# Two edits to a four-layer fused kernel: the second layer's second batch prepared inside the recurrent layer, and VectorE weighting the third attention's last two tiles

## The chip, the core and the metric

The kernel runs on one core of a Trainium2 chip. A core has TensorE (matmuls, with a weight load that overlaps them), VectorE, ScalarE, GpSimd and SyncE, each with its own instruction queue; the engines meet only at semaphores. The metric is the device time of one execution in microseconds (us), given as the median of the runs.

## The reference, cut to what is touched

Eight batches of 56 queries (width 128) go through four layers. Each layer is a cross-attention over a context of 1500 rows and a feed-forward part, both with a residual. The change touches the recurrent feed-forward part of the first layer, the second layer's attention and the third layer's attention:

```python
x = x + _L0_ffn_ref(_layernorm(x), ...)          # recurrent: 8 steps, one per batch
x = x + _L1_xattn_ref(_layernorm(x), ctx_1024, ctx_1024, mask, ...)
x = x + _L1_ffn_ref(...)                         # mixture of experts
x = x + _L2_xattn_ref(_layernorm(x), ctx_1024, ctx_1024, Wq, Wk)

def _L0_ffn_ref(...):
    def step(c, xt):
        ft = sigmoid(xt @ wf.T + c @ uf.T + bf)
        it = sigmoid(xt @ wi.T + c @ ui.T + bi)
        gt = tanh(xt @ wc.T + c @ uc.T + bc)
        return ft * c + it * gt, None

def _L1_xattn_ref(...):
    k = split_heads(input_k @ w_k)               # keys and values: the context alone
    v = split_heads(input_v @ w_v)
    attn = softmax(where(mask == 0, NEG, q @ k.T / sqrt(8)))

def _L2_xattn_ref(...):                          # 16 heads of 8, no value matrix
    scores = einsum(q, k) * SCALE
    cutoff = top_k(scores, 32)[..., -1:]
    w = softmax(where(scores >= cutoff, scores, -inf))
    e = einsum(w, v)
```

The keys and values of the second layer depend on the context and the weights, not on x.

## The kernel before

Every engine's program is written out by hand: the order of the Python calls is the order in its queue, and semaphores name each count that is waited for. Nothing is scheduled by a compiler.

**First and second attention** (`rows_pe`, `rows_act`, `rows_dve`). A batch has 8 tiles of two heads (112 rows x 1500 scores). TensorE turns the exponentials of tile k (L830), multiplies the last third of tile k-1 with the values (L848), makes the scores of tile k+3 (L814) and does at most two "items" of the next batch: `kt` n is a third of the keys (one matmul of 500 columns, L776), `v` n is a quarter of the values (three matmuls of 128 columns, L781), `zt` and `y` end the batch before. `SLOTS` is the table that puts them in the steps; for the second layer seven steps of a batch carry one `kt` or `v` of the batch after it. They go through PSUM bank 3; VectorE takes `kt` out (L1940), ScalarE takes `v` out (L1479). GpSimd builds the masked queries of batch b+2 (L536) and, in the second layer, normalises the context in NAT for later use (L551, L553).

**Prologue of the second layer.** Batch 0 of the second layer has nothing before it, so its seven pieces (`kt` 0 to 2, `v` 0 to 3) are made by `rows_pe(1, start="early")`: four ahead of the recurrent layer and three in its steps. `prologue_bank` gives each a PSUM bank; its TensorE part waits until that bank's last user is out (`after`, a count of `prep_out1`).

**The recurrent layer.** Each step t is a ring through three engines: TensorE adds the cell's product to the gates (L1296, three matmuls), ScalarE makes three gates (L1778 to L1780), VectorE makes the new cell (L2311 to L2314), and TensorE starts again. In between TensorE does what step t+1 needs of x (L1288), in every second step an output product (L1303), and then a `value_piece` (steps 0 to 2) or a matmul whose result nobody reads (L1308). ScalarE's evacuation of the piece stands behind the gates of its own step and ahead of those of the next. Behind the last step `ln_pe(2, XN, 6)` runs six more unread matmuls (L745) while VectorE normalises.

**Third attention** (`top_pe`, `top_act`, `top_dve`, GpSimd's `weights`). 56 tiles of 128 rows x 1500 scores, g = 0 to 55. VectorE's step g ends the search for the 32nd largest score of tile g (`limit`, L2237), interleaved with the first part of the search of tile g+1. ScalarE writes E = exp(scores - max) (L1699) into a single buffer, so E of tile g waits for P of tile g-1. GpSimd's `weights` makes P = (SC >= limit) (L660) and P = P * E (L664). TensorE turns P (L1154) and multiplies it with the values (L1166); ScalarE copies the sums out (OU2, L1708). `fold_weights` (L1111, L1112) multiplies weights of the fourth layer for the head pair with the batch's number; it writes bank 3, which `add_heads` (L1199) uses too.

**The end of the third attention.** Behind tile 55 TensorE does: turn three weight matrices (L1102), fold (L1111, L1112), `add_groups` (L1190, needs OU2), wait for ScalarE to have saved the fold, `add_heads` (L1199). ScalarE copies out W3T, OU2 (L1708), OR (L1713) and the fold (L1667, L1668). VectorE needs OR for three small operations (L2252 to L2261), whose result is `add_heads`' operand.

## Time and profile before

| | us |
|---|---|
| median of three runs | 1951.28 |
| runs, lowest to highest | 1949.75 to 1956.28 |
| the profiled execution | 1952.64 |
| its span from first to last instruction | 1950.7 |

| engine | busy us | share of the span |
|---|---|---|
| TensorE, matmuls | 1658.2 | 85% |
| VectorE | 1366.4 | 70% |
| ScalarE | 1032.9 | 53% |
| GpSimd | 717.0 | 37% |

The stages by time: first attention to 356, recurrent layer 356 to 389, second attention 390 to 689, its experts to 758, third attention 768 to 1436, its experts to 1487, fourth layer to the end. A stage's shares differ much from those of the table: in the second attention TensorE is busy nearly all the time, in the third VectorE is. In rows of a timeline the first column is the start, the second the length from the first to the last end of what the row merges; "x6" counts instructions, of which a float32 matmul has two. The bracket says how long the engine was idle before it and whose result ended that.

### The profile page before, as it was taken

How to read it: one execution, taken by the hardware profiler on the slowest of the kernel's cores; microseconds unless marked ns; L12 is line 12 of the kernel's file. 1: busy time of each engine (PE TensorE's matmuls, PEld its weight loads, DVE VectorE, ACT ScalarE, POOL GpSimd, SP SyncE). 2: the span in 40 equal slices, each digit the busy share in tenths (PEclk: the TensorE clock that was granted, in tenths of full speed). 3: DMA queues.
4: the chain of work that ended last, by engine and by line, in shares of the span. 5: the costliest groups of instructions: out<-in, count | busy, mean ns of one | idle time of the engine just before them, and what ended most of it. 6: DMA issues, size and time to landing. Idle time of an engine off the chain costs nothing.

```text
span 1950.7 us, 33260 instructions
## 1 busy us (share of the span) xinstructions
PE 1658.2 (85%) x11364; PEld 965.2 (49%) x11364; DVE 1366.4 (70%) x2319; ACT 1032.9 (53%) x1529; POOL 717.0 (37%) x337
## 2 busy tenths in 40 slices
PE   5999999899999998667767776777689999999997
PEld 3666666656666665334333343333355345444444
DVE  3666666356556523999999998999922877776764
ACT  3556666466666642555545554555444655555542
POOL 3000040053352201676666766666622322222221
PEclk8999999999999988778787887888879999999998
DMA  3100123011111101101101011010000000000000
GB/s 105 49 33 32 45 92 92 17 48 73 56 63 66 51 1 52 32 5 34 38 1 37 4 33 29 9 37 4 18 1 11 22 17 16 16 16 16 0 0 5
DMA packets 20726, 62.18 MB, mean 32 GB/s; under 512 B 3423, under 2 KB 10640, under 8 KB 20628
## 3 DMA queue, kind: packets, MB, share of 16 engines
q1 hardware_dynamic: 17604, 53.50, 8.1%
q0 software_dynamic: 3024, 7.47, 1.4%
q8 instruction: 50, 0.82, 0.2%
q14 instruction: 48, 0.39, 0.1%
HBM read 48.45 MB, written 12.52 MB: 31 GB/s over the span
## 4 chain that ended last, share of the span: by engine, by line
PE 62%; issue 14%; DVE 13%; ACT 5%; POOL 2%; DMA 2%; DVEq 1%; SPq 1%; ACTq 0%; POOLq 0%
PE TR L830 9%; PE PS L955 8%; PE PS L814 7%; PE PS L1140 5%; DVE m L2173 4%; PE PO L848 4%; PE PM L982 4%; PE PO L982 4%; PE PS L781 3%; PE TR L1343 2%; PE PS L1334 2%; DVE VV L2177 2%; PE PS L776 2%; DVE ACC L2177 2%; DMA CT<-ctx_transposed 2%
## 5 line engine op out<-in xcount | busy, mean ns | idle before, releaser
L1140 PE MATMUL PS<-KTT,QP 128*128 128x500 f32 x336 | 245.4, 890 | 143.7 <-ACT ST L1686 123.7
L660 POOL TENSOR_SCALAR ST<-ST,limit 128x1500 f32<-128x1500 f32 x56 | 227.8, 4068 | 215.4 <-DVE limit L2237 215.4
L1140 PEld LDWEIGHTS PS<-KTT,QP 128*128 128x128 f32 x336 | 91.4, 287 | 267.5 <-issue 150.4
L830 PE MATMUL TR<-ident,ST 112*125 112x112 f32 x1536 | 220.8, 280 | 1.6 <-issue 0.9
L830 PEld LDWEIGHTS TR<-ident,ST 112*125 112x125 f32 x1536 | 192.6, 190 | 59.3 <-issue 57.4
L1508 ACT ACTIVATE ST<-TR 125x448 f32<-125x448 f32 x256 | 138.9, 543 | 149.2 <-PE TR L830 149.2
L2173 DVE MAX8 m<-VV 128x8 f32<-128x750 f32 x224 | 202.8, 926 | 0.0
L1499 ACT ACTIVATE ST<-ST,least_r 112x1500 f32<-112x1500 f32 x128 | 196.7, 1537 | 5.4 <-DVE least_r L1907 5.4
L1593 ACT ACTIVATE ST<-PS 125x448 f32<-125x448 f32 (+1 forms) x208 | 112.5, 543 | 156.6 <-PE PS L955 156.3
L664 POOL TENSOR_TENSOR ST<-ST 128x1500 f32<-128x1500 f32 x56 | 188.7, 3370 | 15.6 <-POOL ST L660 15.6
L536 POOL TENSOR_TENSOR QP<-ACC,hm 128x672 f32<-128x672 f32 x16 | 20.8, 1307 | 457.7 <-PE PS L814 354.6
L955 PE MATMUL PS<-QP,KTT 128*125 128x448 f32 (+1 forms) x416 | 170.3, 545 | 4.8 <-ACT ST L1593 4.3
L1907 DVE CUSTOM_DVE_ANT_1 ST<-PS,none 112x1500 f32<-112x1500 f32 x64 | 110.1, 1721 | 68.5 <-PE PS L814 67.3
L1907 DVE CUSTOM_DVE_ANT_0 ST<-PS,MM 112x1500 f32<-112x1500 f32 x64 | 110.1, 1721 | 67.8 <-PE PS L814 67.8
L718 POOL TENSOR_TENSOR mats<-ST 125x1792 f32<-125x1792 f32 x16 | 65.8, 4111 | 247.4 <-ACT ST L1598 247.4
L814 PE MATMUL PS<-KTT,QP 32*112 32x500 f32 x768 | 142.7, 630 | 3.2 <-DVE least_r L1907 2.3
L1919 DVE COPY ST<-TR 125x448 f32<-125x448 f32 x128 | 79.8, 624 | 87.4 <-PE TR L830 86.2
L1677 ACT ACTIVATE SUB<-PS 128x750 f32<-128x750 f32 x56 | 44.6, 797 | 161.1 <-PE PS L1140 161.1
L2177 DVE MATCH_REPLACE8 VV<-m,VV 128x750 f32<-128x750 f32 x140 | 128.9, 924 | 0.0
L848 PE MATMUL PO<-ST,VV 125*17 125x112 f32 x3072 | 123.5, 263 | 0.0
L1154 PEld LDWEIGHTS TR<-ident,ST 128*125 128x125 f32 x672 | 94.5, 203 | 54.1 <-issue 41.8
L1686 ACT ACTIVATE ST<-PS 128x1500 f32<-128x1500 f32 x56 | 79.5, 1420 | 78.1 <-DVE VV L2209 78.1
(343 smaller groups left out, 3077.1 us busy)
## 6 DMA issues: line engine op xcount, KB each, us to landing
NAT<-in_ctx SPq DMA_DIRECT2D x20, 750.0 KB
CT<-ctx_transposed SPq DMA_DIRECT2D x12, 750.0 KB, 10.6
ctx_transposed<-CT SPq DMA_DIRECT2D x8, 750.0 KB, 3.3
ctx_normal<-NAT SPq DMA_DIRECT2D x8, 750.0 KB
NAT<-ctx_normal SPq DMA_DIRECT2D x8, 750.0 KB
big<-in_L_ffn_W POOLq DMA_DIRECT2D x2, 2048.0 KB, 12.9
ST<-in_ctx SPq DMA_DIRECT2D x4, 750.0 KB
ST<-ctx_transposed SPq DMA_DIRECT2D x4, 750.0 KB, 4.6
```

The costliest lines, as they stand in the source:

```text
L660: pool.tensor_scalar(P[:, k % 2, :], SC[:, k % 2, :], limit[:, k % 2:k % 2 + 1], None, ALU.is_ge).then_inc(S("reached"), 1)
L664: pool.tensor_tensor(P[:, k % 2, :], P[:, k % 2, :], E[:, :], ALU.mult).then_inc(S("p_ready2"), 1)
L814: mm = pe.matmul(PS[0:PAIR, n, 0:500], QP[rows_, par, at:at + PAIR], KTT[rows_, par, n * 500:(n + 1) * 500], start=True, stop=True)
L830: mm = pe.transpose(TR[0:CK, (k + r) % 2, m * PAIR:(m + 1) * PAIR], RP[0:PAIR, k % RING, c * CK:(c + 1) * CK], ident[0:PAIR, 0:PAIR])
L848: mm = pe.matmul(PO[QUAD * m:QUAD * m + VW, 0:PAIR], VP[0:CK, par, 4 * r + m, j, :], PR[0:CK, k % 2, 4 * r + m, :], start=(r == 0), stop=( ...
L955: pe.matmul(o, KTT[:, par, c * CK:c * CK + size(c)], QP[:, par, half * UNIT:(half + 1) * UNIT], start=True, stop=True).then_inc(made, 1)
L982: mm = pe.matmul(o[:, 0:UNIT], V3[0:size(c), par, c, :], SU[0:size(c), up, c, :], start=(c == 0), stop=(c == chunks - 1))
L1140: mm = pe.matmul(PS[:, n, 0:500], QP[:, par, 128 * j:128 * j + 128], KTT[:, par, n * 500:(n + 1) * 500], start=True, stop=True)
L1499: act.activation(RP[0:PAIR, k % RING, :], RP[0:PAIR, k % RING, :], ACT.Exp, scale=-1.0, bias=least_r[:, k % RING:k % RING + 1]).then_inc(S ...
L1907: dve.tensor_tensor_reduce(out=RP[0:PAIR, k % RING, :].rearrange("p (n x) -> p n x", n=ROLLS), in0=PS[0:PAIR, 0:ROLLS, 0:500], in1=mask, s ...
L2173: return mark(dve.max(into[:, 8 * r:8 * r + 8], of))
L2177: return mark(dve.match_replace(out=of, in_to_replace=found[:, 8 * r:8 * r + 8], in_values=of, imm_value=LOWEST))
```

## The change

1. `Items.at` gives no item for batch 0 of the second layer. Its seven steps lose their `kt` or `v`.
2. The prologue of the second layer has 14 pieces: seven of batch 0, then the same seven of batch 1. Four come ahead of the recurrent layer, one in each of its eight steps (`kt` 0, 1, 2 and `v` 0, 1 of batch 1 in steps 3 to 7, where the unread matmuls were), and the last two behind it. These two replace two of the six unread matmuls, and ScalarE takes them out between `std_act(2)` and `turned_act(2)`.
3. GpSimd's `weights` stops at tile 53. For tiles 54 and 55 VectorE does one `scalar_tensor_tensor`, (SC >= limit) * E, right behind the tile's `limit`.
4. The last `fold_weights` comes behind the last `add_groups`, in PSUM bank 2, and TensorE no longer waits for `w3_saved` ahead of the last `add_heads`.

```diff
     def at(self, b, j, half):
 
+        if self.layer == 1 and isinstance(b, int) and b == 0:
+            return None
         what = self.slots.get((j, half))
...
-            at = (((0, 1, 2, 3, 0, 1, 3, 4, 5, 3), (0, 1, 2, 3, 2, 3, 2)))[layer][p]
+            at = (((0, 1, 2, 3, 0, 1, 3, 4, 5, 3), (0, 1, 2, 3, 2, 3, 2, 3, 5, 2, 3, 5, 2, 3)))[layer][p]
...
-            for k in range(NT, 2 * NT):
+            for k in range(NT, 2 * NT - 2):
                 weights(NB // 2 - 1, k)
...
-                fill(waiting, PS[:, 3, 0:T] if k in (2, 4, 6) else None)
+                fill(waiting, PS[:, 1, 0:T] if k == 2 else PS[:, 3, 0:T] if k in (4, 6) else None)
...
-                    prepare(prologue_bank(layer, p), 0, 0, 0, items.prep[p], after)
+                    n = len(items.prep)
+                    prepare(prologue_bank(layer, p), p // n, p // n, 0, items.prep[p % n], after)
...
-                    return lambda t: piece(4 + t, 3 + t)
+                    return lambda t: piece(4 + t, (3, 4, 5, 6, 0, 7, 8, 9, 10, 11)[t])
...
-                fold_weights(NB - 1)
                 add_groups(NB // 2 - 1, 2 * NT - 1)
-                pe.wait_ge(S("w3_saved"), NB)
+                fold_weights(NB - 1, 2)
                 add_heads(NB - 1, HQ)
...
-                if t < 3:
-                    value_piece(t)
-                else:
-                    pe.matmul(PS[:, 3, 0:2 * PAIR], ident[:, :], ones[:, 0:1].to_broadcast([128, 2 * PAIR]),
-                              start=True, stop=True)
+                value_piece(t)
...
-            ln_pe(2, XN, 6)
+            value_piece(NB)
+            value_piece(NB + 1)
+            ln_pe(2, XN, 4)
...
-                if t < 3:
-                    piece(4 + t)
+                piece(4 + t)
...
-            ln_act(2)
+            std_act(2)
+            piece(4 + NB)
+            piece(5 + NB)
+            turned_act(2)
...
                         dve.tensor_reduce(limit[:, at:at + 1], least[:, :], X_AX, ALU.max)\
                            .then_inc(S("cut_ready"), 1)
+                        if isinstance(g, int) and g >= TILES - 2:
+                            dve.wait_ge(S("cut_ready"), g + 1)
+                            dve.wait_ge(S("e_ready"), g + 1)
+                            dve.wait_ge(S("tr_ready2"), 3 * (g - 1) + TR_PRIME)
+                            if g == TILES - 2:
+                                dve.wait_ge(S("p_ready2"), g + PRIME)
+                            dve.scalar_tensor_tensor(P[:, at, :], SC[:, at, :], limit[:, at:at + 1], E[:, :],
+                                                     ALU.is_ge, ALU.mult).then_inc(S("p_ready2"), 1)
```

TensorE's queue in the recurrent layer, steps 3 to 5, before (L1296 the cell's product, L1288 the next step's input, L1303 the output product, L1308 the unread matmul):

```order
381 L1296 MATMUL PS<-cst,mats 128x56 x3
382 L1288 MATMUL PS<-XNT,mats 128x56 x3
383 L1308 MATMUL PS<-ones,ident 128x224
384 L1296 MATMUL PS<-cst,mats 128x56 x3
385 L1288 MATMUL PS<-XNT,mats 128x56 x3
386 L1303 MATMUL TR<-mats,XNT 120x128
387 L1308 MATMUL PS<-ones,ident 128x224
388 L1296 MATMUL PS<-cst,mats 128x56 x3
389 L1288 MATMUL PS<-XNT,mats 128x56 x3
390 L1308 MATMUL PS<-ones,ident 128x224
```

The same steps and the end of the layer in the changed kernel (its lines are three further down; L779 makes a `kt`, L784 a `v`, L748 is the unread matmul):

```order
381 L1299 MATMUL PS<-cst,mats 128x56 x3
382 L1291 MATMUL PS<-XNT,mats 128x56 x3
383 L779 MATMUL PS<-ST,mats 128x500
384 L1299 MATMUL PS<-cst,mats 128x56 x3
385 L1291 MATMUL PS<-XNT,mats 128x56 x3
386 L1306 MATMUL TR<-mats,XNT 120x128
387 L779 MATMUL TR<-ST,mats 128x500
388 L1299 MATMUL PS<-cst,mats 128x56 x3
...
398 L1311 MATMUL PO<-mats,last_cell 120x128
399 L784 MATMUL PS<-mats,ST 125x128 x6
400 L748 MATMUL PS<-ones,ident 128x448 x4
```

A `kt` of 500 columns stands where an unread matmul of 224 stood, ahead of the cell's product of the next step.

VectorE's queue at the last two `limit`s, before (MAX and MATCH_REPLACE are the search of tile 55):

```order
1030 L2237 TENSOR_REDUCE limit<-least 128x1
1031 L2177 MATCH_REPLACE ACC<-m,ACC 128x750
...
1039 L2225 TENSOR_TENSOR least<-m 128x17
1040 L2237 TENSOR_REDUCE limit<-least 128x1
1041 L2271 TENSOR_TENSOR X<-PS,X 56x128
```

And in the changed kernel:

```order
1027 L2241 TENSOR_REDUCE limit<-least 128x1
1028 L2249 SCALAR_TENSOR_TENSOR ST<-ST,limit 128x1500
1029 L2181 MATCH_REPLACE ACC<-m,ACC 128x750
...
1037 L2229 TENSOR_TENSOR least<-m 128x17
1038 L2241 TENSOR_REDUCE limit<-least 128x1
1039 L2249 SCALAR_TENSOR_TENSOR ST<-ST,limit 128x1500
1040 L2283 TENSOR_TENSOR X<-PS,X 56x128
```

The first new operation stands ahead of the rest of tile 55's search, the second directly behind the last `limit`.

TensorE's queue behind tile 55, before (L1102 turns weights, L1111 and L1112 fold, L1190 is `add_groups`, L1199 `add_heads`):

```order
1101 L1102 MATMUL PS<-ident,ST 128x128 x3
1102 L1111 MATMUL PS<-ST 128x128
...
1105 L1112 MATMUL PS<-ST 128x128
1106 L1190 MATMUL PM<-stack,LT 128x27
1107 L1199 MATMUL PS<-ZS,same 56x32 x7
```

And in the changed kernel, with four lines added to each number:

```order
1095 L1106 MATMUL PS<-ident,ST 128x128 x3
1096 L1194 MATMUL PM<-stack,LT 128x27
1097 L1115 MATMUL PS<-ST 128x128
...
1100 L1116 MATMUL PS<-ST 128x128
1101 L1203 MATMUL PS<-ZS,same 56x32 x7
```

`add_groups` has moved ahead of the four folding matmuls.

## Rows read from the trace of the kernel before

**Rows 1.** Timeline, recurrent layer: start, length, engine, line, operation, idle before.

```profile
358.12 0.59 ACT L1476 ACTIVATE KTT<-PS 128x500 f32<-128x500 f32 x1
...
371.13 0.22 DVE L2311 TENSOR_TENSOR gtmp<-gates,cst 128x56 f32<-128x56 f32 x1 [2.17 <-ACT gates L1780]
...
374.14 0.88 PE L1296 MATMUL PS<-cst,mats 128*128 128x56 f32 x6 [0.38 <-DVE cst L2314]
...
375.06 0.31 ACT L1778 ACTIVATE gates<-PS,col 128x56 f32<-128x56 f32 x1 [1.66 <-PE PS L1296]
...
375.80 0.55 PE L1308 MATMUL PS<-ones,ident 128*128 128x224 f32 x2
...
376.51 0.88 PE L1296 MATMUL PS<-cst,mats 128*128 128x56 f32 x6 [0.17 <-DVE cst L2314]
```

**Rows 2.** Windows: span, busy by engine, granted clock (1.00 is full), DMA share, GB/s.

```profile
376.00:384.00 8.00, 6.59 (x45) 5.07 (x44) 2.15 (x12) 2.12 (x9) 0.00 (x0) 1.00 0.01 2
...
1434.00:1436.00 2.00, 1.49 (x14) 1.38 (x14) 0.37 (x2) 1.28 (x1) 0.00 (x0) 0.50 0.05 12
```

**Rows 3.** Timeline of TensorE, second attention, batch 0 (steps with items).

```profile
405.65 1.10 PE L814 MATMUL PS<-KTT,QP 32*112 32x500 f32 x6 [0.18 <-DVE least_r L1907]
...
406.68 1.10 PE L776 MATMUL PS<-ST,mats 128*128 128x500 f32 x2
...
407.62 0.59 PE L830 MATMUL TR<-ident,ST 112*125 112x112 f32 x4
...
436.21 1.10 PE L814 MATMUL PS<-KTT,QP 32*112 32x500 f32 x6
```

**Rows 4.** Timeline of TensorE, second attention, last batch, steps without items.

```profile
654.33 1.10 PE L814 MATMUL PS<-KTT,QP 32*112 32x500 f32 x6
...
668.98 1.10 PE L814 MATMUL PS<-KTT,QP 32*112 32x500 f32 x6
```

**Rows 5.** Timeline of GpSimd, second attention.

```profile
460.90 1.31 POOL L536 TENSOR_TENSOR QP<-ACC,hm 128x672 f32<-128x672 f32 x1 [20.88 <-PE PS L814]
```

**Rows 6.** Timeline of the third attention's last two tiles, 54 and 55.

```profile
1406.09 1.55 ACT L1699 ACTIVATE ST<-ST,nb 128x1500 f32<-128x1500 f32 x1
...
1408.13 0.17 DVE L2237 TENSOR_REDUCE limit<-least 128x1 f32<-128x17 f32 x1
...
1416.33 0.17 DVE L2237 TENSOR_REDUCE limit<-least 128x1 f32<-128x17 f32 x1
...
1421.05 3.34 POOL L664 TENSOR_TENSOR ST<-ST 128x1500 f32<-128x1500 f32 x1 [0.28 <-POOL ST L660]
...
1424.45 2.07 PE L1154 MATMUL TR<-ident,ST 128*125 128x128 f32 x8 [2.81 <-POOL ST L664]
```

**Rows 7.** VectorE by line: two-input operations; the L2043 row is min/median/max ns.

```profile
L2043 DVE TENSOR_TENSOR ACC<-ACC,ST x64: 1091/1093/4696, 1511.0 to 1892.9; 125x896 f32<-125x896 f32 x64
...
L2048 DVE TENSOR_TENSOR ACC<-ACC 125x448 f32<-125x448 f32 x16 | 10.0, 625 | 0.5
...
L2368 DVE SCALAR_TENSOR_TENSOR X<-TR,gt,X 120x128 f32<-120x128 f32 x64 | 18.1, 344 | 63.9 <-PE TR L1343 63.9
```

**Rows 8.** Timeline behind tile 55: OU2, fold, `add_groups`, heads' weighting, `add_heads`.

```profile
1430.36 0.27 ACT L1708 ACTIVATE LT<-PO 128x128 f32<-128x128 f32 x1
...
1430.52 0.49 PE L1111 MATMUL PS<-ST 64*128 64x128 f32 x2 [0.58 <-ACT ST L1740]
...
1432.40 0.62 PE L1190 MATMUL PM<-stack,LT 128*128 128x27 f32 x2
...
1433.93 0.39 DVE L2261 TENSOR_TENSOR ZS<-OR,rdm 128x224 f32<-128x224 f32 x1
...
1434.42 1.49 PE L1199 MATMUL PS<-ZS,same 128*56 128x32 f32 x14 [1.40 <-ACT big L1668]
```

**Rows 9.** Timeline of the layer norm behind the third attention.

```profile
1438.14 1.12 DVE L1874 TENSOR_SCALAR XN<-X,mv,rstd 120x128 f32<-120x128 f32 x4
...
1440.94 0.96 PE L752 MATMUL PM<-ident,XN 120*128 120x120 f32 x4
```

More of the change, by code:

```diff
@@ L66, in __init__ @@
     def __init__(self, layer):
+        self.layer = layer
         self.order = [SLOTS[layer][at] for at in sorted(SLOTS[layer])]
@@ L1103, in turn_weights, with fold_weights @@
                     mm.then_inc(S("w3_turned"), 1)
-                def fold_weights(b):
+                def fold_weights(b, bank=3):
                     pe.wait_ge(S("w3_out"), b + 1)
@@ L1110, in fold_weights @@
                         of = slice(a * DH3, (a + 1) * DH3)
-                        pe.matmul(PS[:, 3, a * D:(a + 1) * D], W3T[of, 0, :], W3T[of, 1, :], start=True, stop=True)
-                        pe.matmul(PS[:, 3, (2 + a) * D:(3 + a) * D], W3T[of, 2, :], W3o[of, :],
+                        pe.matmul(PS[:, bank, a * D:(a + 1) * D], W3T[of, 0, :], W3T[of, 1, :], start=True, stop=True)
+                        pe.matmul(PS[:, bank, (2 + a) * D:(3 + a) * D], W3T[of, 2, :], W3o[of, :],
                                   start=True, stop=True).then_inc(S(("w3_half", "w3_folded")[a]), 1)
@@ L1531, in piece @@
                 def piece(p):
-                    evacuate(prologue_bank(layer, p), 0, 0, items.prep[p], p)
+                    n = len(items.prep)
+                    evacuate(prologue_bank(layer, p), p // n, p // n, items.prep[p % n], p)
                 if start == "early":
@@ L1662, in keys_out, with folded_out @@
                        .then_inc(S("k_ready2"), 1)
-                def folded_out(b):
+                def folded_out(b, bank=3):
                     act.wait_ge(S("w3_folded"), b + 1 + PRIME)
-                    act.activation(G3[:, bass.ds(2 * b, 2), :], PS[:, 3, 0:2 * D], ACT.Copy)
-                    act.activation(M3[:, bass.ds(2 * b, 2), :], PS[:, 3, 2 * D:4 * D], ACT.Copy)\
+                    act.activation(G3[:, bass.ds(2 * b, 2), :], PS[:, bank, 0:2 * D], ACT.Copy)
+                    act.activation(M3[:, bass.ds(2 * b, 2), :], PS[:, bank, 2 * D:4 * D], ACT.Copy)\
                        .then_inc(S("w3_saved"), 1)
@@ L1761, in top_act @@
                 heads_out(NB - 1)
-                folded_out(NB - 1)
+                folded_out(NB - 1, 2)
             act.wait_ge(S("const"), 1)
```

## The prediction

> **What bounds the kernel now.** The change works in three places, and each has another bound, so I read the timeline of each place first and the shares of the page last.
>
> In the second attention TensorE is the bound. Its score matmuls start at 405.65 in step 0 and at 436.21 in step 7 of batch 0 [rows 3], seven steps in 30.56 us, with hardly an idle time shown; the steps of the last batch that carry no item start at 654.33 and, four steps later, at 668.98 [rows 4], 3.66 us each. The difference between 4.37 and 3.66 is the item.
>
> In the recurrent layer a chain is the bound, not an engine: a step lasts from one cell product at 374.14 to the next at 376.51, 2.37 us [rows 1]. In it TensorE has a gap that the unread matmul fills, and ScalarE sits idle for 1.66 us ahead of its gates [rows 1].
>
> At the end of the third attention VectorE's search sets `limit`, and then GpSimd is alone on the path: from the last `limit`, ready at 1416.33 + 0.17 = 1416.50, to the first turn of tile 55 on TensorE at 1424.45 [rows 6] pass 7.95 us in which no other engine does anything that the end waits for. Behind tile 55 comes a short ladder of TensorE, ScalarE and VectorE up to `add_heads` at 1434.42 [rows 8].
>
> **Part 1: batch 0 of the second attention without items.** What goes from the path is 30.56 us less seven steps of 3.66 us (25.62), so 4.9 us. Could another engine become the bound in several bare steps in a row? The four bare steps of the last batch already run at 3.66 us each back to back [rows 4]; there VectorE and ScalarE have the same work per tile as batch 0 will have. GpSimd's queries for batch 3 come at 460.90 after it had been idle for 20.88 us waiting for TensorE's scores [rows 5]; a batch that ends 5 us earlier takes that from its idle time. The three `kt` copies leave VectorE and the four `v` copies leave ScalarE, which gains nothing there, since both wait for TensorE. The next load of transposed context (SyncE waits for batch 1's values) may start earlier and runs beside another load that only GpSimd waits for, with the same slack. I take 4.9 us, bounds 4.5 to 5.2.
>
> **Part 2: the seven pieces in the recurrent layer.** A `kt` takes TensorE 406.68 to 407.62, 0.94 us, until the next matmul starts [rows 3]. The unread matmul of 224 columns that it replaces starts at 375.80 and ends at 376.35 (0.55 us), with the next cell product at 376.51 [rows 1]. In an odd step the gap begins 0.2 us earlier, for lack of the output product, so `kt` 0 and `kt` 2 just fit. In step 4, `kt` 1 would start some 0.1 us ahead of the shown row, at 375.7, and hold TensorE to 376.64, against 376.51: 0.13 us late. The `v` pieces are shorter, and steps 1 to 3 show that such pieces fit: they are of the same kind as those of steps 0 to 2. On ScalarE a copy of 500 columns takes 0.59 us [rows 1] and has the 1.66 us of idle time; the piece is ready some 0.2 us after TensorE ends it, so it ends at about the time at which the gates want to start, 377.42 in that step. One thing I can't explain: in step 2 VectorE starts at 371.13 after an idle time of 2.17 us [rows 1], 0.40 us later than in the other steps. If the copy ahead of the gates does this and not chance, five more steps could pay it, 2.0 us. The two pieces behind the last step replace two unread matmuls on TensorE and are copied while ScalarE waits for the layer norm. I take +0.2 us; bounds 0 and +2.2.
>
> **Part 3: tiles 54 and 55 on VectorE.** The duration of the new operation is in no row. The nearest are additions with both inputs in SBUF: 448 elements take 0.625 us and 896 take 1.093 [rows 7], so 1.045 ns for each element more, and 1500 take 1.093 + 604 x 1.045 / 1000 = 1.72 us. The `scalar_tensor_tensor` of 128 elements takes 0.344 us [rows 7], and by the same line a two-input operation of 128 takes 0.29; that is 0.05 more. I take 1.78 us. The lower bound is 1.72. As the upper bound the longest of the additions took 4.696 us [rows 7], but then GpSimd was at work, and here it has nothing to do behind tile 53. So the upper bound that I use is half the rate, 3.35 us (below).
>
> Tile 54: `limit` is ready at 1408.30 and its exponentials at 1406.09 + 1.55 = 1407.64 [rows 6]. So the operation waits for nothing; its slack is 0.66 us. P is ready at about 1410.1. What is queued behind it is the rest of tile 55's search, which is back to back up to the last `limit`, so that moves by 1.78 + 0.1 for the semaphore, to 1418.38. Tile 55's exponentials only want P of tile 54 and ScalarE, both free from 1411 on: ready at about 1412.3, long before. P of tile 55 is ready at 1418.43 + 1.78 = 1420.21, and TensorE starts 0.06 later, at 1420.27 and not 1424.45: 4.2 us. Tile 54 on TensorE, which now starts at about 1410.4, is over by 1415 or so and not in the way.
>
> **Part 4: groups ahead of folding.** OU2 is ready at 1430.63; TensorE has started to fold at 1430.52 and reaches `add_groups` at 1432.40 [rows 8]. From its end at 1433.02 the heads take to 1433.93 + 0.39 = 1434.32, that is 1.30 us, and `add_heads` starts at 1434.42 [rows 8]. In the new order `add_groups` starts at 1430.7 and ends at 1431.2 (its 0.62 us partly overlaps), the heads are ready at 1432.5, and TensorE folds from 1431.2 for 1.9 us (1430.52 to 1432.40) to 1433.1. `add_heads` then waits for TensorE itself: 1433.1 and not 1434.42, 1.3 us. Bounds 0.9 (each fold at the slower clock) and 1.8 (the heads are last). The wait for `w3_saved` goes too; it would now be the last, by some 0.8 us, were bank 2 not used. ScalarE's saving of the fold moves behind OR and beside `add_heads`, where the next thing that ScalarE does waits for the layer norm anyway.
>
> **Sum.** 4.9 - 0.2 + 4.2 + 1.3 = 10.2 us off the profiled execution's 1952.64: 1942.4. The median of the runs, 1951.28, is 1.36 lower, and the three runs lie within 6.5 us. Forecast for the median: 1941.1 us.
>
> **Rivals.**
>
> *Half rate.* The new operation reads two float32 tiles from SBUF, and the trace has no `scalar_tensor_tensor` that does: the one of L2368 reads one input from PSUM. If it moved one element in two of the additions' element times, it would take 1500 x 1.045 x 2 / 1000 + 0.2 = 3.35 us. Each of the two stands on the path, so 2 x 1.57 = 3.1 us come back, and part 3 gives 1.1 us. Time 1944.2. For it speaks only that no row excludes it; against it, that the additions of [rows 7] read both inputs from SBUF at the full rate. Chance 0.2. The Trainium skill, "Vector Engine (DVE) Microarchitecture Reference", section "Points that are easy to get wrong", states this very thing: such an operation with two non-bf16 inputs in SBUF halves its throughput. By that rule this rival would be the forecast; the rows show neither.
>
> *The copies lengthen the ring.* If the 0.40 us of step 2 comes with every piece whose copy stands between two steps' gates, part 2 costs 2.2 us: 1943.1. Against it: steps 0 and 1 have a copy too, and step 1 has the plain 2.37 us. Chance 0.1.
>
> *TensorE keeps its clock in the tail.* At 1434 to 1436 the granted clock is 0.50, 1.2 GHz [rows 2], and the unread matmuls behind `add_heads` run until 1440.94, although the layer norm is ready at 1438.14 + 1.12 = 1439.26 [rows 9]. In the changed kernel the idle time of 1.40 us ahead of `add_heads` [rows 8] is nearly gone. If the clock were at 2.4 GHz from tile 55 on, the turn of 2.07 us [rows 6] would halve (1.0), `add_heads` too (0.7), and the 1.6 us behind the norm would go: 3.3 us, 1937.8. Against it: TensorE is still idle for some 5 us ahead of tile 55, and an idle time of that size is what stood ahead of 0.50 before. Chance 0.12.
>
> *The second attention starts at the slow clock.* This is the one way to the other side. The unread matmuls keep TensorE going at a granted 1.00 through the recurrent layer [rows 2]; four of six remain behind it, the rest are pieces that wait for copies. Should the clock fall to 1.2 GHz there and stay down, a TensorE-bound step of 3.66 us would take nearly twice that, 3 us or more on top. It decides from the fourth slow tile on (10.2 / 3), and all eight of batch 0 would give 24 us: 1965. Against it: the pieces take TensorE longer than the matmuls that they replace, and nothing new waits. Chance 0.03.
>
> *The change does not reach the end.* If loads or GpSimd's normalising gate the batches once TensorE is ahead, 4.9 us are lost: 1946.0. The idle time of 20.88 us speaks against it. Chance 0.05.
>
> **How the numbers follow.** The forecast has 0.5, the rivals 0.5 together. The half rate and the ring can meet (1946); tail clock and forecast can meet (1938). With the spread of a median of three, about 2 us, the range 1936.5 to 1946.5 leaves out some 2 in 10. A measurement of this kernel can tell about 0.3%, 5.9 us, from no change. Faster by more than that is every time under 1945.4: the forecast, the tail clock, and most of the half rate and of the ring, 0.82. Within 0.3%: the rest of these and the loss of part 1, 0.15. Slower: 0.03.
>
> **What would show it.** In the profile after: score matmuls of the second attention's batch 0 at 3.66 us from the first on; recurrent steps of 2.37 us with one of 2.5; the two new VectorE operations at 1.8 us each (3.3 at half rate), the last `limit` 10.1 us behind the one before it (8.2 before), and the first turn of tile 55 at 1.9 us behind it (7.95 before); `add_heads` 2.5 us behind OU2's end (3.8 before). The prediction is wrong if a recurrent step with a `kt` takes 2.8 us, if batch 0 waits for a load, or if the new operation waits for exponentials.

## The result, and the profile after

| | before | after |
| --- | --- | --- |
| median, us | 1952.42 (5 runs, 1949.75 to 1956.28) | 1935.04 (5 runs, 1933.2 to 1939.5) |
| profiled execution, its span, us | 1952.64, 1950.7 | 1935.04, 1932.9 |

The ratio is 0.9916, 95% interval 0.9900 to 0.9931: 17.4 us less, where 10.2 were forecast. The time lies 1.5 us under the range. So the first question is not whether the edits did what they should, but where the other 7 us are.

The edits, in the order of the prediction. Score matmuls of the second attention's batch 0, TensorE's timeline of the changed kernel ([rows 3] before):

```profile
400.31 1.10 PE L817 MATMUL PS<-KTT,QP 32*112 32x500 f32 x6 [0.18 <-DVE least_r L1911]
...
403.84 1.10 PE L817 MATMUL PS<-KTT,QP 32*112 32x500 f32 x6
...
425.72 1.10 PE L817 MATMUL PS<-KTT,QP 32*112 32x500 f32 x6
```

Seven steps in 25.41 us, 3.63 each; before they took 30.56. That is 5.15 us. Three steps of the recurrent layer on TensorE, and one `kt` copy on ScalarE ([rows 1] before):

```profile
368.81 0.88 PE L1299 MATMUL PS<-cst,mats 128*128 128x56 f32 x6
...
370.46 1.00 PE L779 MATMUL TR<-ST,mats 128*128 128x500 f32 x2
371.30 0.77 PE L1299 MATMUL PS<-cst,mats 128*128 128x56 f32 x6
...
373.56 0.88 PE L1299 MATMUL PS<-cst,mats 128*128 128x56 f32 x6
```
```profile
371.50 0.59 ACT L1477 ACTIVATE KTT<-TR 128x500 f32<-128x500 f32 x1 [1.08 <-PE TR L779]
372.11 0.31 ACT L1780 ACTIVATE gates<-PS,col 128x56 f32<-128x56 f32 x1
```

The step with `kt` 1 takes 2.49 us (368.81 to 371.30), the next 2.26, and from one layer norm to the next the layer takes 28.22 us for 28.21 before. The tail ([rows 6, 8] before), VectorE first, then TensorE:

```profile
1389.86 1.78 DVE L2249 SCALAR_TENSOR_TENSOR ST<-ST,limit 128x1500 f32<-128x1500 f32 x1
...
1399.62 0.17 DVE L2241 TENSOR_REDUCE limit<-least 128x1 f32<-128x17 f32 x1
1399.83 1.78 DVE L2249 SCALAR_TENSOR_TENSOR ST<-ST,limit 128x1500 f32<-128x1500 f32 x1
```
```profile
1401.66 2.07 PE L1158 MATMUL TR<-ident,ST 128*125 128x128 f32 x8 [4.30 <-DVE ST L2249]
...
1408.06 0.40 PE L1194 MATMUL PM<-stack,LT 128*128 128x27 f32 x2 [0.75 <-ACT LT L1710]
1408.39 0.48 PE L1115 MATMUL PS<-ST 64*128 64x128 f32 x2
...
1410.37 1.51 PE L1203 MATMUL PS<-ZS,same 128*56 128x32 f32 x14
...
1416.43 0.57 PE L755 MATMUL PM<-ident,XN 120*128 120x120 f32 x4
```

The new operation takes 1.78 us, the last `limit` starts 9.97 us behind the one before it, and the first turn of tile 55 starts 1.87 us behind the last `limit`'s end; from the limit of tile 54 to that turn pass 12.01 us for 16.32. `add_heads` starts 2.37 us behind the end of OU2 (ScalarE's copy of the sums), where 3.79 stood.

Then I cut both traces at events that both have. Each column is the length of a stretch; the second pair is from a second profiled execution of either kernel (e1 and e5 below):

| stretch, us | before | after | before, again | after, again |
| --- | --- | --- | --- | --- |
| start to the first turn of layer 0 | 42.74 | 38.35 | 40.24 | 40.18 |
| to the norm ahead of the recurrent layer | 318.37 | 317.43 | 319.11 | 318.70 |
| recurrent layer, norm to norm | 28.21 | 28.22 | 29.09 | 28.24 |
| to the norm behind the second attention | 305.08 | 298.90 | 304.84 | 299.24 |
| to the first limit of the third attention | 92.66 | 92.73 | 92.59 | 90.58 |
| loop: to the limit of tile 54 | 621.07 | 614.02 | 620.93 | 614.91 |
| to the first turn of tile 55 | 16.32 | 12.01 | 16.31 | 12.01 |
| to the norm behind the third attention | 16.49 | 14.77 | 16.49 | 16.00 |
| to the end | 509.76 | 516.47 | 509.80 | 514.24 |

Three rows are not the change's code at all: the start (4.4 us, gone in the second pair), the loop of the third attention (6 to 7 us less in both pairs) and the end (4.4 to 6.7 us more in both). The row of the second attention has 5.6 to 6.2 us less, where the edit was forecast to give 4.9.

### The profile page after: what moved, and what is told of

It is laid out like the page before. It is cut to its first block, busy times and chain, and to the rows that moved or that the text cites. A ratio compares the mean times of both kernels' runs of the same rounds, so it can differ in the third digit from the quotient of the medians.

```text
span 1932.9 us, 33225 instructions
## 1 busy us (share of the span) xinstructions
PE 1647.5 (85%) x11350; PEld 959.9 (50%) x11350; DVE 1368.8 (71%) x2318; ACT 1033.3 (53%) x1532; POOL 701.1 (36%) x333
## 4 chain that ended last, share of the span: by engine, by line
PE 62%; issue 14%; DVE 13%; ACT 5%; DMA 2%; DVEq 1%; POOL 1%; SPq 1%; ACTq 0%; POOLq 0%
PE TR L833 9%; PE PS L959 8%; PE PS L817 7%; PE PS L1144 5%; DVE m L2177 5%; PE PO L851 4%; PE PM L986 4%; PE PO L986 4%; PE PS L784 2%; PE TR L1344 2%; PE PS L1335 2%; DVE VV L2181 2%; DVE ACC L2181 2%; PE PS L779 2%; DMA CT<-ctx_transposed 2%
## 5 line engine op out<-in xcount | busy, mean ns | idle before, releaser
L1144 PE MATMUL PS<-KTT,QP 128*128 128x500 f32 x336 | 239.8, 872 | 137.2 <-ACT ST L1688 116.9
L663 POOL TENSOR_SCALAR ST<-ST,limit 128x1500 f32<-128x1500 f32 x54 | 219.5, 4065 | 204.1 <-DVE limit L2241 204.1
L1144 PEld LDWEIGHTS PS<-KTT,QP 128*128 128x128 f32 x336 | 90.6, 285 | 259.6 <-issue 148.9
L667 POOL TENSOR_TENSOR ST<-ST 128x1500 f32<-128x1500 f32 x54 | 181.9, 3369 | 15.1 <-POOL ST L663 15.1
L1911 DVE CUSTOM_DVE_ANT_0 ST<-PS,MM 112x1500 f32<-112x1500 f32 x64 | 110.1, 1720 | 68.0 <-PE PS L817 66.5
L1911 DVE CUSTOM_DVE_ANT_1 ST<-PS,none 112x1500 f32<-112x1500 f32 x64 | 110.1, 1720 | 63.7 <-PE PS L817 62.5
L1736 ACT ACTIVATE ST<-TR 125x512 f32<-125x512 f32 x168 | 94.2, 598 | 49.3 <-PE TR L1158 49.2
```

What stands on the lines that cost most here:

```text
L663: pool.tensor_scalar(P[:, k % 2, :], SC[:, k % 2, :], limit[:, k % 2:k % 2 + 1], None, ALU.is_ge).then_inc(S("reached"), 1)
L667: pool.tensor_tensor(P[:, k % 2, :], P[:, k % 2, :], E[:, :], ALU.mult).then_inc(S("p_ready2"), 1)
L1144: mm = pe.matmul(PS[:, n, 0:500], QP[:, par, 128 * j:128 * j + 128], KTT[:, par, n * 500:(n + 1) * 500], start=True, stop=True)
L1911: dve.tensor_tensor_reduce(out=RP[0:PAIR, k % RING, :].rearrange("p (n x) -> p n x", n=ROLLS), in0=PS[0:PAIR, 0:ROLLS, 0:500], in1=mask, s ...
```

## Experiments

Each was compared with the kernel before on the same chip; its own medians there lay between 1951.4 and 1956.1 us.

**e1, e2, e3, e4: the same kernel, and the parts one by one.** e2 has parts 1 and 2 of the change alone, e3 part 3, e4 part 4, each its own hunks of the diff above.

> The kernel before, unchanged, once more. The two traces differ by 5.3 us in the first 360 us (granted clock 0.50 at 40 to 45 us before, 1.00 after) and by 7.0 us in the third attention's loop, both in code that the change does not touch. Theory A (these are differences between executions, not of the change): this trace ends the first 360 us or the loop of the third attention (from the first limit to the limit of tile 54, 621.1 us before, 614.0 after) at another time than the first trace of the same kernel, by several us. Theory B (the change sets them, through the times at which the stages begin): first turn at 42.7, first cell product at 362.3, loop of 621 us again, each within 1 us. Median 1951 to 1953 in both.

> Parts 1 and 2 alone (second attention's batch 0 bare, seven pieces in the recurrent layer); tiles 54 and 55 and the fold as before. By the edits alone 4.9 to 5.1 us less than before: about 1947. If the 5 us earlier start of the third attention is what its loop gains 7 us by, the loop falls from 621 to 614 us here too, and the time is about 1940. The start of the kernel: first turn at 42.7 if chance or code position has no part in it.

> Part 3 alone: tiles 54 and 55 weighted by VectorE. By the edit alone 4.3 us less: about 1948. The new operation 1.78 us each; last limit 10.0 us behind the one before; first turn of tile 55 1.9 us behind it. The loop of the third attention stays at 621 us if only an earlier start of it shortens it; it falls to 614 if the difference lies in how the code is laid out or in chance.

> Part 4 alone: the groups ahead of the fold, in bank 2. By the edit alone 1.4 us less in the wait ahead of add_heads (2.4 us behind OU2 for 3.8) and at most 0.5 more behind it: about 1950.5. All ahead of it as before: loop 621 us, first turn 42.7.

| | ratio to before | 95% | loop, us |
| --- | --- | --- | --- |
| e1, before again | 1.0006 | 0.9993 to 1.0019 | 620.93 |
| e2, parts 1 and 2 | 0.9932 | 0.9911 to 0.9953 | 614.87 |
| e3, part 3 | 0.9981 | 0.9972 to 0.9991 | 621.12 |
| e4, part 4 | 0.9999 | 0.9988 to 1.0010 | 620.92 |

Part 3 gives 3.7 us. Part 4 gives nothing that can be measured, though its `add_heads` starts 2.52 us behind OU2 as wanted; the interval, 2.3 us less to 2.0 more, does not exclude the 1.3 us that were forecast. Parts 1 and 2 give 13.3 us, not 4.7. Together 17: the parts add up, and the surplus sits with the pieces. The loop is the sharper measure: so far 620.9 to 621.1 us in four executions with the old second attention, 614.0 and 614.9 in two with the new one. The start is chance: 40.2, 40.7, 40.5 and 43.2 us to the first turn in e1 to e4.

**e5, e6, e7, e8: is it the time at which the loop begins?** e5 is the changed kernel once more. e6 and e7 put a delay into the kernel before and e8 into the changed one: an unread ScalarE operation in the layer norm ahead of the third attention. The edit of e6 and e8 (2600 columns in e7):

```diff
+                if k == 4:
+                    act.activation(shift[:, 0:1200], ones[:, 0:1].to_broadcast([128, 1200]), ACT.Copy)
                 act.activation(XNT...
```

> The changed kernel, unchanged, once more. So far four kernels with the old second attention had a loop of the third attention (first limit to the limit of tile 54) of 620.9 to 621.1 us, and two with the new one 614.0 and 614.9. Theory B (the change sets the phase between the loop and the changes of TensorE's granted clock): 614.0 within 1 us again. Theory A (chance of one execution): some other value, 621 among them. The stretch from the norm behind the third attention to the end: 516.5 us if it belongs to the kernel, 509.8 to 514.3 if not.

> The kernel before with one ScalarE activation of 1200 columns (about 1.2 us, result unread) in the chain between the first feed-forward part and the third attention. By that work alone 1.2 us more: about 1955. Theory B: the loop of the third attention leaves 621.0 us, by 1 to 7 us in either direction, though nothing in it is changed. Rival (the loop gets its 614 us from something else that the pieces change, such as loads or the layout of the code): 621.0 within 0.3 us, as in four kernels so far.

> The same with 2600 columns, about 2.4 us later. By that work alone about 1956. Theory B: a loop other than 621.0 us, and other than with the shorter delay. Rival: 621.0 within 0.3 us.

> The changed kernel with the same activation of 1200 columns at the same place. By that work alone 1.2 us more than the changed kernel: about 1936.5. Theory B: the loop leaves 614.0 us, perhaps back to 621. Rival: 614.0 within 1 us.

The ratios are 0.9913 (0.9896 to 0.9930), 0.9998, 1.0008 and 0.9921; the loops 614.91, 620.30, 618.65 and 616.71 us. The delays arrive at the first limit as 0.5, 2.4 and 1.3 us. So a shift does change the loop, by 0.7 and 2.4 us less in the kernel before and by 1.8 to 2.7 more in the changed one (one execution each; without a shift, repeats differ by 0.2 and 0.9 us), but it never carries one kernel over to the other. Theory B, that the change sets the phase between the loop and the changes of the granted clock, is a part of it and not the whole. Comparing the tiles showed why: under all shifts tiles 13, 27 and 41 take 11.05 to 11.08 us in the kernels with the old second attention and 10.70 to 10.80 in the new ones, tiles 21 and 35 14.7 to 15.2 and 13.7 to 14.0. That is 3 us, and it does not move.

**e9, e10, e11, e12: hold the clock up in the loop.** Where the score matmuls start behind an idle time of TensorE, six of them take twice as long: 5.37 us in the first row below, 2.68 in the last. Changed kernel (second execution), then the kernel with five unread matmuls per tile, the same tile on TensorE's timeline:

```profile
952.96 5.37 PE L1144 MATMUL PS<-KTT,QP 128*128 128x500 f32 x6 [2.18 <-ACT ST L1688]
```
```profile
951.69 4.04 PE L748 MATMUL TR<-ones,ident 128*128 128x448 f32 x10
955.57 2.68 PE L1144 MATMUL PS<-KTT,QP 128*128 128x500 f32 x6
```

The edit of e9, e10 (5 for 8) and, on the kernel before, e11; and that of e12:

```diff
                     if j == NT - 1:
                         turn_weights(b)
+                    if not (isinstance(g, int) and g == TILES - 1):
+                        fill(8)
```
```diff
                     if j in (1, 2, 3) and not (isinstance(b, int) and b == NB - 1):
+                        if j == 1:
+                            fill(2)
                         keys(i, k // NT + 1, j - 1)
...
+                    if not (isinstance(g, int) and g == TILES - 1):
+                        fill((4, 0, 0, 0, 4, 0, 5)[j])
```

> The changed kernel with eight unread matmuls of 448 columns behind each tile of the third attention but the last, where TensorE is idle for 3 to 5 us and its granted clock falls to 0.50. Theory (tiles of more than 10.7 us are score matmuls at the slow clock: 5.37 us for six at 0.50, 2.6 at 1.00): the clock stays at or near 1.00, the tiles that take 11 to 14 us fall toward 10.7, and the loop from 614 us to 580 to 600; time 1905 to 1925. Rival (those tiles are long for another reason, VectorE's own work or loads): the loop stays within 5 us of 614, or the unread matmuls delay the scores and it grows.

> The same with five unread matmuls per tile (about 1.9 us at the fast clock, half of the idle time). Theory: part of the gain, a loop of 590 to 614 us, since a shorter idle time is left and the clock falls in fewer tiles. Rival: 614 us within 5 us.

> The kernel before with the eight unread matmuls per tile. If the change's extra 6.5 us in the loop come through the granted clock alone, they vanish once the clock stays up in both: the loop is the same in this kernel and in the changed one with eight unread matmuls within 1 us, and the two differ by what the edits and the other stretches give, 11 to 14 us. If the pieces shorten the loop in another way, this loop is 6 us longer than the other.

> The changed kernel with unread matmuls only where the profile of the run with five per tile shows a gain: in each batch five behind its tile 6, four behind its tiles 0 and 4, and two ahead of the wait for the next batch's load in its tile 1; none behind tiles 1, 2, 3 and 5. Theory: the tiles third in their batch of score order (12.0 to 12.7 us) come to 10.9 as with five everywhere, and the ones behind them stay at 12.5 and do not become 15.4: a loop of 600 to 606 us, time 1922 to 1932. Rival: the load that the tile behind waits for takes back what the scores gain, loop 612 or more, time within 3 us of the changed kernel.

| | ratio to before | 95% | loop, us |
| --- | --- | --- | --- |
| e9, after, 8 per tile | 1.0425 | 1.0408 to 1.0443 | 705.98 |
| e10, after, 5 per tile | 0.9927 | 0.9909 to 0.9944 | 620.11 |
| e11, before, 8 per tile | 1.0472 | 1.0442 to 1.0503 | 706.65 |
| e12, after, at chosen tiles | 0.9850 | 0.9817 to 0.9882 | 600.55 |

My expectation for e9's loop was more than 100 us too low: I took an unread matmul for 0.4 us at full clock. The trace counts each one as two (x16 for eight), and it takes 0.79 us, so eight take 6.3 us:

```profile
887.32 6.31 PE L748 MATMUL TR<-ones,ident 128*128 128x448 f32 x16
893.47 2.68 PE L1144 MATMUL PS<-KTT,QP 128*128 128x500 f32 x6
```

That makes TensorE the bound of most tiles (mostly 12.3 to 13.9 us). Under it the two kernels have the same loop within 0.7 us, but that shows little, since VectorE's gaps are then hidden whatever makes them. e10 shows the mechanism tile by tile: tile 17 goes from 11.92 to 10.87, but tile 18, whose keys wait for a load, from 12.55 to 15.42, as its unread matmuls stand ahead of its scores. e12 leaves those out: 13.5 us less in the loop than the changed kernel's first execution, and the median is 1924.21 us.

**e13, e14, e15: is it where VectorE's code lies?** The fixed 3 us have a row. VectorE's waits of the kernel before, then of the changed one (from what, us in total, times, longest):

```profile
DVE ACC L2177 <- issue: 7.7, 5, 3.5
```
```profile
DVE VV L2209 <- issue: 2.5, 2, 1.3
DVE ACC L2181 <- issue: 2.4, 2, 1.3
DVE VV L2181 <- issue: 0.9, 3, 0.3
```

VectorE stands still for "issue": the profile shows nothing that it waits for. The hardware loop (the same instructions run again, for two batches or 14 tiles at a time) makes three passes, and the longest gaps are in the first tile of the second and of the third, tiles 21 and 35; the first pass has none. Gaps of 0.3 us stand in tiles 13, 27 and 41 of the kernel before and in tiles 16, 30 and 44 of the changed one. The timeline at tile 21 of the kernel before, and of the changed one:

```profile
1014.93 0.92 DVE L2173 MAX8 m<-VV 128x8 f32<-128x750 f32 x1
1019.31 0.09 DVE L2177 MATCH_VALUE_LOAD ACC<-m,ACC 128x8 f32 x1 [3.46 <-issue]
```
```profile
1001.25 0.93 DVE L2177 MAX8 m<-VV 128x8 f32<-128x750 f32 x1
1003.48 0.09 DVE L2181 MATCH_VALUE_LOAD ACC<-m,ACC 128x8 f32 x1 [1.30 <-issue]
1003.56 0.92 DVE L2181 MATCH_REPLACE8 ACC<-m,ACC 128x750 f32<-128x750 f32 x1
1005.67 0.94 DVE L2209 TENSOR_TENSOR VV<-PS,SUB 128x750 f32<-128x750 f32 x1 [1.19 <-issue]
```

The loop's code is the same; what differs is that three instructions fewer stand ahead of it on VectorE, the three `kt` copies of batch 0. The edit puts 3, 13 or 8 trivial ones there:

```diff
             dve.wait_ge(S("q_ready"), 2)
+            for j in range(3):
+                dve.memset(unread[:, j:j + 1], 0.0)
             rows_dve(1)
```

> The changed kernel with three memsets of one column each (unread) on VectorE ahead of the second attention, where it waits anyway: as many instructions as the change took from VectorE ahead of the third attention's loop (the three kt copies). Theory C (part of the loop's gain is where VectorE's code lies): the gap on VectorE that no semaphore explains becomes one of 3.3 to 3.8 us again in the first tile of each pass (tiles 21 and 35), where the changed kernel has two of 1.1 to 1.5, and a gap of 0.30 is back in tiles 13, 27 and 41 (10.70 to 11.06); so about 3 us more in the loop than the changed kernel. Rival (the gaps come from the clock or from loads): they stay as in the changed kernel.

> The kernel before with thirteen such memsets, which puts the loop's code sixteen instructions behind where the changed kernel has it. Theory C: the gaps of 3.46 and 3.33 us in tiles 21 and 35 change; if the place counts in steps of sixteen instructions, they become those of the changed kernel (1.2 and 1.2), and the loop falls from 621.0 to about 618. Rival: gaps and loop as before within 0.3 us.

> The changed kernel with eight such memsets. Theory C: gaps in tiles 21 and 35 other than in the changed kernel (2.4 us in sum per pass), between 2 and 4 us, and the small gap of 0.30 in other tiles than 16, 30 and 44; the loop differs from 614.5 by up to 3 us. Rival: gaps as in the changed kernel.

| | ratio to before | 95% | loop, us | VectorE's gaps in it, us |
| --- | --- | --- | --- | --- |
| before | | | 621.07 | 7.7 |
| after | 0.9916 | 0.9900 to 0.9931 | 614.02 | 5.8 |
| e13, after + 3 | 0.9936 | 0.9919 to 0.9952 | 620.37 | 7.9 |
| e14, before + 13 | 0.9950 | 0.9932 to 0.9968 | 613.22 | 2.2 |
| e15, after + 8 | 0.9895 | 0.9879 to 0.9912 | 612.58 | 2.5 |

VectorE's waits in e13, e14 and e15:

```profile
DVE ACC L2182 <- issue: 7.9, 5, 3.6
```
```profile
DVE ACC L2178 <- issue: 2.2, 2, 1.1
```
```profile
DVE ACC L2182 <- issue: 2.5, 2, 1.4
```

This settles the loop. Three unread memsets give the changed kernel the old kernel's loop back, gap for gap and tile for tile (11.05 us in tile 13, 12.71 in tile 17, 14.78 in tile 21); thirteen of them give the old kernel a loop as short as the changed kernel's. The memsets move more than the loop: from the norm behind the second attention to the first limit e13, e15 and e16 take 89.2 to 89.3 us, the changed kernel 90.6 and 92.7. It is not a matter of sixteen instructions, as e14's expectation had it: the gaps became smaller than those of the changed kernel.

**e16: both finds.** e12 with the eight memsets of e15.

> The changed kernel with both finds: unread matmuls at chosen tiles, and eight memsets on VectorE that move its code. If the two are independent, the gaps on VectorE fall from 7.0 to about 2.5 us in sum and the loop from 600.6 by 2 to 3 us to about 598; time about 1921. If the code's place worked only through the clock (which the unread matmuls hold up), the loop stays at 600.6 within 0.5.

Ratio 0.9814 (0.9796 to 0.9833), median 1916.65 us: the fastest here. The loop takes 597.11 us, 3.44 less than e12; tiles 21 and 35 give 2.6 of it and tiles 16, 30 and 44 1.07. VectorE's gaps fall by 3.6 us, from 5.9 to 2.3. With the clock held up, moving the code thus gives the gaps themselves. The rival (no gain at a held clock) falls. Two lines of its page, VectorE's busy tenths and the granted clock in 40 slices, show the loop (slices 17 to 29) with VectorE at 9 throughout and the clock at 8 or 9, where the page of the changed kernel has 7 and 8 as well:

```profile
DVE  3666666356556523999999999999923877777763
...
PEclk8999999999999999889989998999889999999998
```

## Why the prediction missed

**Part 1** was forecast at 4.9 us and gave 5.15 in the seven steps. A collision that I had excluded took 0.3 of it back (0.7 in the second execution). I wrote that an earlier batch end takes its time from GpSimd's idle time. But GpSimd's normalising of the next context did not move with the steps, and in the changed kernel VectorE reaches batch 1's first `rdv` while it still runs. GpSimd's timeline, then VectorE's, there and in the next batch:

```profile
432.59 3.45 POOL L556 TENSOR_TENSOR NAT<-NAT,b1B 125x1536 f32<-125x1536 f32 x1 [0.18 <-POOL NAT L554]
```
```profile
434.42 1.65 DVE L1961 TENSOR_TENSOR rdv<-rdp,pm 112x16 f32<-112x16 f32 x1
...
470.97 0.17 DVE L1961 TENSOR_TENSOR rdv<-rdp,pm 112x16 f32<-112x16 f32 x1
```

Sixteen elements take 1.65 us and not 0.17; the operation ends at 436.07, GpSimd's at 436.04. From the VectorE operation on the scores ahead of it (L1911) to the one behind it pass 5.67 us instead of 4.49, of which 0.34 reach TensorE's scores. The Trainium skill, "Trainium Architecture — The Big Picture", section "What this means for kernel authors", says that VectorE and GpSimd share a pair of ports to SBUF under an exclusive lock; the ends of the two operations agree with that. The table's row has 6.18 and 5.60 us less, for the attention's end is shorter too: from the scores of the last tile to the norm 17.2 us pass in all ten executions with the new second attention and 17.8 to 18.0 in all eight with the old one, and the norm's transposes come 0.5 to 0.6 us earlier. The granted clock is 1.00 there (676.5 to 678.5) where the kernel before has 0.58 (687.0 to 689.4), and the matmul with `mats` (L789 before) takes 0.43 us for 0.66. The prediction has no term for that.

**Part 2**: 0.2 forecast, 0.01 measured. `kt` 1 is late as forecast (2.49 us), and the following step gives it back. The unexplained 0.40 us of step 2 is there again in the changed kernel and did not multiply, so that rival falls. The layer takes 28.2 us in all ten executions with the new pieces; with the old ones it takes 28.2 in four and 29.1 in the other four, so in the second pair it is 0.85 shorter.

**Part 3**: 4.2 forecast, 4.31 measured. The operation takes 1.78 us, the estimate to the digit. The half-rate rival falls; e3 has 1.78 us too. The Trainium skill, "Vector Engine (DVE) Microarchitecture Reference", section "Points that are easy to get wrong", says that such an operation with two non-bf16 inputs in SBUF has its throughput halved. This one, with two float32 inputs in SBUF, does not: by the prediction's estimate 1500 elements at half rate would have taken 3.35 us.

**Part 4**: 1.3 forecast, 1.42 measured ahead of `add_heads`. In e4 nothing that can be measured of it reaches the end.

**The sum** is the step that failed: "10.2 us off the profiled execution's 1952.64". It took every stretch that the diff leaves alone to keep its length. Besides the end of the second attention (above), these did not.

- *The loop of the third attention, 6 to 7 us less.* Shown by e13 to e15: it is the place of VectorE's code behind the three `kt` copies that went, of which the prediction says that they gain nothing. The gaps in sum fall by only 1.9 us, from 7.7 to 5.8. Five tiles with a shorter gap give 2.9 us (0.3 to 0.4 each in tiles 13, 27 and 41, 0.9 to 1.0 each in tiles 21 and 35), and 0.3 us of gap is new in each of tiles 16, 30 and 44. The other 4 us of the first pair are in tiles where no gap is shorter: tile 17 has none in either kernel and takes 12.72 us before, 11.53 after and 10.87 in e12 with the clock held. So after an altered gap the score matmuls meet the granted clock at another moment; that is the reading that fits. e6 and e7 show that a mere shift moves such tiles by up to 2.4 us in sum; e16 against e12 shows that with the clock held only the gaps' own part remains. That the place happened to be a better one was luck of the layout: with three more instructions the changed kernel's loop is 620.37 us. The Trainium skill, "Runtime: NRT & Kernel Launch", section "Instruction fetch mechanics", says that an engine reads its code in sequence ahead of need and that a taken branch to code outside of that has to fetch it first. The long gaps stand in the first tile of the second and third pass, behind the loop's backward branch, and follow the code's place; the runs don't show more of the fetching than that.
- *Behind the third attention, 4.4 to 6.7 us more.* From the norm's transposes to the first unit of the last layer (its first `rmx`) 78.5 us pass in the kernel before, e1, e6 and e7, and 80.8 to 81.2 in all the other executions. Windows of the kernel before, then of the changed one (us, busy by engine, granted clock, DMA, GB/s):

```profile
1446.00:1454.00 8.00, 8.00 (x38) 5.74 (x38) 2.97 (x23) 4.55 (x7) 0.00 (x0) 0.79 0.00 0
```
```profile
1410.00:1416.00 6.00, 5.61 (x22) 3.37 (x21) 2.84 (x14) 2.24 (x4) 0.63 (x1) 0.51 0.00 0
1416.00:1422.00 6.00, 4.84 (x22) 2.81 (x20) 0.00 (x0) 4.29 (x5) 0.00 (x0) 1.00 0.01 3
1422.00:1430.00 8.00, 8.00 (x26) 5.40 (x26) 2.97 (x23) 3.59 (x6) 0.00 (x0) 0.57 0.00 0
```

  The first and the last of these windows start 5 to 6 us behind the transposes of their kernel. At 1422 to 1430 TensorE is busy all the time at a granted 0.57, where the kernel before has 0.79, and issues 26 matmuls for 38. The rest of the 4.4 to 6.7 us lies mostly behind the last unit, where 52.1 us pass in the kernel before and e1, 55.8 in e6, e7 and the changed kernel's first execution, and 53.6 in its second. So part 4 is not seen in the time because a slower clock takes it back, and perhaps some of part 3 too (e3's ratio gives 3.7 us for an edit of 4.3). The edits of the tail are not needed for that: e2 and e14, whose tails are the old ones, have 80.9 and 81.0 us as well. In them the tail is 1.1 us shorter without an edit (23.5 us from the last `limit` to the transposes for 24.6), so it is the time at which the tail starts or ends that seems to decide. What it has to meet was not tested. The rival "TensorE keeps its clock in the tail" did not come about: the granted clock is 0.51 up to 1416, and the turn still takes 2.07 us.
- *The start, 4.4 us less in the first pair* is chance of one execution: 39.7 to 43.2 us in the eight executions with the old second attention, 38.4 to 42.9 in the ten with the new one. Without the first two rows of the table the pairs differ by 12.5 and 14.8 us, the medians by 17.4 and 17.8 (e5: 1938.33 for 1956.10); 2.6 to 5 us lie between. Most of that spread is one more stretch that went with the change, the experts of the second layer: 65.8 to 65.9 us between the two norms' transposes in all eight executions with the old second attention, 62.8 to 63.2 in nine of the ten with the new one, and 66.1 in the tenth, the first profile of the changed kernel. There the granted clock behind the first transposes is 0.68 (682.9 to 690.0), in e5 it is 1.00. What sets it, and 2 to 3 us of the medians' difference, stay open.

Of the rivals none came about: no half rate, no longer ring, no clock kept in the tail, no slow second attention, and the gain of batch 0 does reach the end. None of them was about what decided. The range was too narrow because it held little but costs of the edits; apart from the rivals on the clock no term in it stood for a changed place of code or another phase of the clock, though the trace of before had the five gaps.

## What to carry to other kernels

An edit of a few us is measured together with what it does to unchanged code: count the instructions that it adds or removes ahead of every hardware loop of each engine, and look at the rows with "issue" in an engine's waits, before and after; here the place that the loop got when three small copies went was worth more than a part written for 4 us. Test the place of code by adding trivial instructions ahead of the loop (up to 13 of them gave 612.6 to 621.1 us for the same loop) before crediting an edit. And where an engine idles for some us ahead of matmuls on the path, a few unread matmuls gain (13.5 us of the loop here), but only at the tiles that don't already wait for a load, and with their duration taken from the trace.

## What was not expected of the hardware

- VectorE stands still for 1.1 to 3.8 us in the first tile of the second and third pass of a hardware loop (not of the first), and in some layouts for 0.3 us at one more place of every pass, by where its code lies: with three instructions fewer than in the kernel before, one gap of 3.3 to 3.8 us is two of 1.1 to 1.5; with five or thirteen more it is one of 1.1 to 1.4.
- An operation of VectorE on 16 elements with both inputs in SBUF took 1.65 and 2.04 us while GpSimd worked on 1536 columns, and 0.17 us otherwise.
- A `scalar_tensor_tensor` with two float32 inputs in SBUF runs at the rate of an addition: 1.78 us for 1500 columns.
- A delay ahead of a loop changed the loop's own length: with 2.4 us more ahead of it (e7) the loop took 618.65 us for 621, and the time was 1957.08 for 1956.1 us (ratio 1.0008, 0.9998 to 1.0018).
